# A two-layer graph network on 8 cores: layer norm 0 cut another way, the first bias sent through W2, all work orders rewritten

## The chip, the cores and the metric

One Trainium2 chip, all 8 of its cores. Each core runs the same program on its own eighth of the rows. The metric is the device time in microseconds of the slowest core; less is better.

## What is computed

A graph of 4096 nodes with 256 features; `adj` is a dense 4096 x 4096 matrix in float32. Two layers, each with a layer norm and a ReLU ahead of it and a residual around it:

```python
def _L0_gnn_ref(x, adj, W1, b1, W2, b2):
    h = x @ W1.T + b1
    h = h @ W2.T + b2
    A = adj + eye
    r_inv_sqrt = power(A.sum(axis=1), -0.5)
    return (r_inv_sqrt[:, None] * A * r_inv_sqrt[None, :]) @ h
def _L1_gnn_ref(x, adj, W, b):
    d_inv_sqrt = adj.sum(axis=1) ** (-0.5)
    return relu((d_inv_sqrt[:, None] * adj * d_inv_sqrt[None, :]) @ x @ W + b)
h = maximum(_layernorm(x), 0);  x = x + _L0_gnn_ref(h, adj, W1, b1, W2, b2)
h = maximum(_layernorm(x), 0);  x = x + _L1_gnn_ref(h, adj, W, b)
```

A layer norm subtracts the row's mean and divides by the root of its variance plus 1e-5. The hidden width of layer 0 is 128.

## The kernel before

The 4096 nodes are cut into 8 groups of 512. `adj` is read as 64 tiles (r, c), each 512 x 512 numbers or 1.05 MB; a core's own group is number 7 (`OWN`), since the inputs are rotated per core. Every core computes layer 0 for all 8 groups (so it reads the whole of `adj`, and nothing passes between cores), and layer 1 only for group 7 (the `own` steps, at the end).

**Layer 0.** `U[c]` is relu(layernorm(x[c])) @ W1.T + b1, scaled by the row factor d0[c], the degree of group c to the power -0.5. Row group r of the sum is the total over c of tile (r, c) times `U[c]`. d0[c] needs the row sums of all 8 tiles (c, 0..7), so a tile (r, c) with c < r can be multiplied when it comes (`row` steps), while one with c >= r must be kept or loaded once more until `U[c]` is ready (`col` steps, and `late` for c = 7). When a tile with c >= r first arrives, its row sums are taken either on VectorE (`sum`: it adds the tile up into `rsum`, which `fold` and `deg` turn into degrees) or on TensorE (`ones`: a product with the two-column `pick_one`). A step `ones`, `row`, `col` or `late` is 16 fp32 matmuls, which the trace counts as 32.

**Getting U.** For each group g: `x` is loaded (`x g`), VectorE takes `stats g` (BN_STATS, BN_AGGR), GpSimd turns them into scale and bias (`norm g`), ScalarE applies both with the ReLU (`relu0 g`, 4 instructions), TensorE transposes (`turn g`) and multiplies by W1 (`hidden g`), ScalarE copies the transpose out of PSUM in between (`turned0 g`), VectorE adds b1 (`ubias g`). After `deg g`: `degA g`, `pow0 g` (GpSimd), `d0 g`, `scaleU g` finish U.

**After layer 0.** For each row group: `lateadd`, `turn0`, `proj` (times W2), `x1` (residual), `stats2`, `norm2`, `relu`, `yhi`/`ylow` and at last `own` (24 fp32r matmuls, with the tiles (7, c) split into `ohi` on ScalarE and `olo`/`olov` on GpSimd and VectorE).

**What sets the order.** Each engine runs its steps strictly in the order of a table of text: `PE_ORDER`, `DVE_ORDER`, `ACT_ORDER`, `POOL_ORDER`, and `LOAD_ORDER` for SyncE, which issues all transfers into one queue. `t r c k` loads tile (r, c) into slot k of 18 (`tiles` 0 to 12, `more_tiles` 13 to 17); its transfer is issued only when every reader of the tile that was in the slot is done, and all later entries stand behind it. So an engine that waits holds back everything that is listed behind. `col` steps accumulate in PSUM banks 4 and 5, which the `add` step (VectorE) must have read before the next `col` starts. The slots 14 to 17 hold the early `x` groups first.

Of the kernel before, what the change touches and what calls it, by code (L numbers as in the profile page):

```python
# [43 lines left out]

PE_ORDER = """
ones 0 4, turn 0, turn 1, ones 0 6, hidden 0, hidden 1, turn 2, deg 0, ones 1 2, turn 3, hidden 2, hidden 3
row 1 0, turn 4, col 0 0, hidden 4, ones 1 6, turn 5, deg 1, hidden 5, row 2 0, turn 6, col 1 1, hidden 6
col 0 1, row 2 1, turn 7, hidden 7, deg 2, row 3 0, col 2 2, row 3 1, col 1 2, row 3 2, col 0 2, deg 3
row 4 0, row 4 1, col 3 3, row 4 2, col 2 3, row 4 3, col 1 3, deg 4, col 0 3, row 5 0, col 4 4, row 5 1
col 3 4, row 5 2, col 2 4, row 5 3, col 1 4, row 5 4, col 0 4, deg 5, row 6 0, row 6 1, col 5 5, row 6 2  # L50
col 4 5, row 6 3, col 3 5, row 6 4, col 2 5, row 7 0, col 1 5, row 6 5, col 0 5, deg 6, row 7 1, row 7 2
col 6 6, row 7 3, col 5 6, row 7 4, col 4 6, row 7 5, col 3 6, row 7 6, col 2 6, deg 7, col 1 6, col 0 6
late 0, late 2, turn0 0, late 3, proj 0, turn0 2, late 4, proj 2, turn0 3, late 6, proj 3, turn0 4, late 1
proj 4, turn0 6, late 5, turn0 1, proj 6, late 7, proj 1, turn0 5, own 0, proj 5, turn0 7, own 2, own 3
proj 7, own 4, own 6, own 1, own 5, own 7
"""
DVE_ORDER = """
sum 0 0, sum 0 1, sum 0 2, stats 0, sum 0 3, stats 1, sum 0 5, stats 2, stats 3, sum 0 7, ubias 0, ubias 1
fold 0, sum 1 1, degA 0, stats 4, d0 0, sum 1 3, scaleU 0, ubias 2, stats 5, ubias 3, sum 1 4, sum 1 5
add 0 0, d1 0, ubias 4, sum 1 7, fold 1, sum 2 2, degA 1, stats 6, d0 1, ubias 5, stats 7, scaleU 1, sum 2 3  # L60
sum 2 4, sum 2 5, ubias 6, d1 1, add 1 1, add 0 1, sum 2 6, sum 2 7, fold 2, sum 3 3, ubias 7, degA 2, d0 2
scaleU 2, sum 3 4, d1 2, add 2 2, sum 3 5, sum 3 6, add 1 2, sum 3 7, fold 3, add 0 2, degA 3, sum 4 4, d0 3
scaleU 3, d1 3, sum 4 5, add 3 3, sum 4 6, add 2 3, sum 4 7, fold 4, sum 5 5, add 1 3, degA 4, d0 4, add 0 3
scaleU 4, d1 4, sum 5 6, add 4 4, sum 5 7, fold 5, add 3 4, add 2 4, sum 6 6, add 1 4, sum 6 7, degA 5, fold 6
add 0 4, d0 5, scaleU 5, d1 5, add 5 5, sum 7 7, add 4 5, add 3 5, add 2 5, add 1 5, add 0 5, degA 6, fold 7
d0 6, scaleU 6, d1 6, add 6 6, add 5 6, add 4 6, add 3 6, add 2 6, degA 7, d0 7, scaleU 7, add 1 6, d1 7
add 0 6, lateadd 0, olov 2 1, lateadd 2, lateadd 3, x1 0, stats2 0, lateadd 4, x1 2, stats2 2, lateadd 6, x1 3
stats2 3, lateadd 1, ylow 0, x1 4, stats2 4, x1 6, lateadd 5, ylow 2, lateadd 7, stats2 6, x1 1, ylow 3
olov 3 0, ylow 4, stats2 1, x1 5, stats2 5, ylow 6, olov 4 1, olov 6 0, x1 7, olov 6 1, olov 1 0, stats2 7
ylow 1, olov 5 0, ylow 5, olov 5 1, olov 7 0, ylow 7  # L70
"""
ACT_ORDER = """
relu0 0, relu0 1, turned0 0, turned0 1, relu0 2, relu0 3, turned0 2, acc 0, turned0 3, relu0 4, relu0 5
turned0 4, turned0 5, acc 1, relu0 6, turned0 6, relu0 7, turned0 7, acc 2, acc 3, acc 4, acc 5, acc 6, acc 7
ohi 0 0, ohi 0 1, ohi 2 0, ohi 2 1, b2a 0, turned 0, b2a 2, turned 2, b2a 3, turned 3, b2a 4, relu 0, turned 4
yhi 0, relu 2, yhi 2, turned 6, b2a 6, relu 3, turned 1, yhi 3, b2a 1, relu 4, turned 5, b2a 5, ohi 3 0, yhi 4
relu 6, turned 7, ohi 3 1, ohi 4 0, b2a 7, yhi 6, ohi 4 1, ohi 6 0, ohi 6 1, ohi 1 0, relu 1, ohi 1 1, yhi 1
relu 5, ohi 5 0, yhi 5, ohi 5 1, relu 7, ohi 7 0, yhi 7, ohi 7 1
"""
POOL_ORDER = """  # L80
norm 0, norm 1, norm 2, norm 3, pow0 0, pow1 0, norm 4, loop 0, norm 5, pow0 1, pow1 1, norm 6, loop 1, norm 7
pow0 2, pow1 2, loop 2, pow0 3, pow1 3, loop 3, pow0 4, pow1 4, loop 4, pow0 5, pow1 5, loop 5, pow0 6, pow1 6
loop 6, pow0 7, pow1 7, loop 7, olo 0 0, olo 0 1, ds 0, olo 2 0, b2 0, ds 2, ds 3, b2 2, b2 3, ds 4, norm2 0
norm2 2, ds 6, b2 4, ds 1, norm2 3, b2 6, norm2 4, ds 5, b2 1, ds 7, norm2 6, b2 5, olo 3 1, olo 4 0, b2 7
norm2 1, norm2 5, olo 1 1, norm2 7, olo 7 1
# [21 lines left out]
def build_program():  # L107
# [20 lines left out]
    for steps, together in ((pe_steps, [("own",)]), (dve_steps, [("stats", "stats2"), ("lov", "olov"), ("add",)]),  # L128
                            (act_steps, [("hi", "ohi")]), (pool_steps, [("norm", "norm2"), ("lo", "olo")])):
        grouped = [kind for kinds in together for kind in kinds]  # L130
        for kinds in together + [(kind,) for kind in {step[0] for step in steps} if kind not in grouped]:
            nth.update(count(steps, *kinds))
# [3 lines left out]
    turned_cols = [step[1:] for step in pe_steps if step[0] == "colT"]
    turned_rows = sorted({r for r, _ in turned_cols})
    turned_groups = sorted({c for _, c in turned_cols})
    plain_adds = [step for step in dve_steps if step[0] == "add" and step[1:] not in turned_cols]
# [732 lines left out]
```

## Time and profile before

| | |
|---|---|
| median of 3 runs | 401.63 us (401.42 to 402.25) |
| the profiled execution's own time | 401.48 us |
| its span, slowest core (core 2) | 399.6 us |
| spans of the 8 cores | 389.8 to 399.6 us |
| TensorE busy | 350.7 us (88%) |
| VectorE, ScalarE, GpSimd busy | 197.1, 89.2, 96.9 us |
| read from HBM | 96.27 MB, 242 GB/s over the span |

The span runs from the first to the last instruction of one core; the device time is about 2 us more. A busy TensorE is one that has a matmul in flight. The chain of work that ended last is 59% TensorE and 27% transfers.

### The profile page before, as it was taken

The page shows a single profiled execution, that of the slowest core. Times are in us where ns is not written, and L with a number is a line of the kernel's source. Part 1 is how long each engine was busy: PE and PEld are TensorE (multiplying, and loading weights), DVE is VectorE, ACT ScalarE, POOL GpSimd, SP SyncE. Part 2 cuts the span into 40 slices and gives each one's busy share as a digit, 9 for nine tenths or more (in the row PEclk, how much of TensorE's full clock was granted, in tenths as well). Part 3 has the DMA queues.
Part 4 walks back from the last instruction along what each step waited for, and adds up shares of the span by engine and source line. Part 5 has one row for each costly group of instructions (what it writes and reads, how often), then busy time and mean ns, then how long its engine had stood idle before and what let it go on. Part 6 is the DMA issues. An engine that isn't in the chain of part 4 may idle for free.

```text
span 399.6 us, 7464 instructions; the slowest of 8 cores (389.8 to 399.6 us)
## 1 busy us (share of the span) xinstructions
PE 350.7 (88%) x2736; PEld 337.4 (84%) x2736; DVE 197.1 (49%) x402; ACT 89.2 (22%) x154; POOL 96.9 (24%) x97
## 2 busy tenths in 40 slices
...
GB/s 203 228 338 340 334 352 332 339 291 313 293 328 323 349 327 339 343 340 337 332 315 265 341 344 351 298 227 257 212 103 279 41 84 78 55 53 2 0 0 53
DMA packets 15731, 97.27 MB, mean 243 GB/s; under 512 B 1744, under 2 KB 2896, under 8 KB 5072
## 3 DMA queue, kind: packets, MB, share of 16 engines
...
q14 instruction: 13, 0.11, 0.1%
HBM read 96.27 MB, written 0.52 MB: 242 GB/s over the span
## 4 chain that ended last, share of the span: by engine, by line
PE 59%; DMA 27%; DVE 6%; SPq 3%; issue 3%; POOL 1%; ACT 0%; DVEq 0%; POOLq 0%; ACTq 0%
PE ps L710 45%; DMA tiles<-adj 21%; DMA more_tiles<-x 7%; PE ps L831 4%; PE ps L833 4%; PE ps L832 4%; PE ps L815 2%; SPq L381 2%; DVE xs L583 1%; DVE stats L480 1%; SPq L350 1%; DVE rsum L512 1%; PE ps L775 1%; DVE mean_neg L487 1%; PE ps L804 1%
## 5 line engine op out<-in xcount | busy, mean ns | idle before, releaser
L710 PE MATMUL ps<-U,tiles 128*128 128x129 f32 (+1 forms) x1536 | 178.8, 277 | 8.5 <-DVE acc L559 4.5
L710 PEld LDWEIGHTS ps<-U,tiles 128*128 128x128 f32 x1536 | 176.0, 193 | 9.6 <-issue 9.6
L559 DVE TENSOR_TENSOR acc<-acc,ps 128x258 f32<-128x258 f32 x56 | 23.2, 422 | 92.5 <-PE ps L710 92.4
L710 PE MATMUL ps<-U,more_tiles 128*128 128x129 f32 (+1 forms) x512 | 61.4, 279 | 4.3 <-DVE acc L559 3.6
L710 PEld LDWEIGHTS ps<-U,more_tiles 128*128 128x128 f32 x512 | 59.9, 195 | 4.6 <-issue 4.6
L439 POOL TENSOR_TENSOR power<-degree,half_neg 128x4 f32<-128x4 f32 x8 | 8.9, 1116 | 201.3 <-DVE degree L532 201.3
L649 ACT ACTIVATE acc<-ps 128x520 f32<-128x520 f32 x8 | 4.8, 604 | 189.1 <-DVE degree L532 189.1
L710 PE MATMUL ps<-pick_one,tiles 128*128 128x2 f32 (+1 forms) x128 | 17.3, 288 | 28.2 <-DMA tiles<-adj 28.2
L710 PEld LDWEIGHTS ps<-pick_one,tiles 128*128 128x128 f32 x128 | 17.0, 217 | 28.2 <-issue 28.1
L512 DVE TENSOR_TENSOR rsum<-rsum,tiles 128x1024 f32<-128x1024 f32 x17 | 20.8, 1224 | 24.3 <-DMA tiles<-adj 24.2
L831 PE MATMUL ps<-hi,Yparts 128*128 128x512 f32 x64 | 25.4, 396 | 0.2 <-DVE Yparts L594 0.2
L833 PE MATMUL ps<-low,Yparts 128*128 128x512 f32 x64 | 24.9, 390 | 0.0
L832 PE MATMUL ps<-hi,Yparts 128*128 128x512 f32 x64 | 24.9, 390 | 0.0
L513 DVE TENSOR_TENSOR rsum<-rsum,tiles 128x1024 f32<-128x1024 f32 x17 | 21.7, 1278 | 1.8
L619 ACT ACTIVATE hY<-more_tiles,ln_bias,ln_scale 128x256 f32<-128x256 f32 x32 | 16.6, 589 | 23.5 <-POOL ln_bias L418 23.4
L464 POOL TENSOR_TENSOR xs<-xs,rsum 128x1024 f32<-128x1024 f32 x8 | 19.6, 2452 | 4.9 <-DMA xs<-x 2.7
L451 POOL TENSOR_TENSOR low<-tiles,hi 128x1024 fp32r<-128x1024 f32 x7 | 16.9, 2424 | 14.0 <-ACT hi L658 14.0
L413 POOL TENSOR_TENSOR ln_scale<-var_eps,half_neg 128x4 f32<-128x4 f32 x8 | 9.1, 1134 | 38.9 <-DVE var_eps L488 38.9
L658 ACT ACTIVATE hi<-tiles 128x1024 fp32r<-128x1024 f32 x16 | 16.5, 1051 | 6.7 <-PE ps L833 6.7
L619 ACT ACTIVATE hY<-xs,ln_bias,ln_scale 128x256 f32<-128x256 f32 x32 | 16.5, 588 | 2.2 <-POOL ln_bias L418 1.1
L755 PE MATMUL ps<-W1s,turned 128*128 128x128 f32 x96 | 14.9, 320 | 1.8 <-ACT turned L644 1.8
L668 ACT ACTIVATE rsum<-b2s,ds 128x256 f32<-128x256 f32 x32 | 13.6, 496 | 10.6 <-POOL ds L458 9.9
...
## 6 DMA issues: line engine op xcount, KB each, us to landing
...
W1s<-W1t SPq DMA_DIRECT2D x1, 128.0 KB, 13.3
...
```

Of the source, the lines that this page charges most:

```text
L451: nc.gpsimd.tensor_tensor(low_half, tile, hi[:, high_of(g, half)[0]].bitcast(F32), ALU.subtract).then_inc(lo_ok, 1)
L464: nc.gpsimd.tensor_tensor(xs[:, i % X_RING], xs[:, i % X_RING], bias2, ALU.add).then_inc(x_b2, 1)
L512: then(nc.vector.tensor_tensor(rsum[:, :, :], rsum[:, :, :], tile[:, 0:2], ALU.add))
L513: last = nc.vector.tensor_tensor(rsum[:, :, :], rsum[:, :, :], tile[:, 2:4], ALU.add)
L559: nc.vector.tensor_tensor(acc[:, at, 0:COL_ONE], acc[:, at, 0:COL_ONE], ps[:, 4 + half, 0:2 * UW].rearrange("p (b n) -> p b n", b=2)[:, :, ...
L619: last = nc.scalar.activation(hY[:, k, b], src[:, b], ACT.Relu, bias=ln_bias[:, m % 2, b:b + 1], scale=ln_scale[:, m % 2, b:b + 1])
L658: nc.scalar.activation(hi[:, place], half_tile(stay[0], half)[0], ACT.Copy).then_inc(hi_ok, 1)
L710: last = nc.tensor.matmul(ps[:, bank, b * UW + cols.start:b * UW + cols.stop], tile[:, j, at:at + P], operand(j), start=opens and b == 0 a ...
L755: last = nc.tensor.matmul(ps[:, bank, b * HID:(b + 1) * HID], copy[:, b // 2, at:at + P], W1s[:, f], start=f == 0, stop=f == KF - 1)
L831: nc.tensor.matmul(ps[:, f, :], Yhi, high[:, j], start=first, stop=False)
L832: nc.tensor.matmul(ps[:, f, :], Ylo, high[:, j], start=False, stop=False)
L833: last = nc.tensor.matmul(ps[:, f, :], Yhi, low_half[:, j], start=False, stop=final)
```

## The change

1. **Layer norm 0.** VectorE takes only the sum of each row of `x` and the negative mean (`mean g`). ScalarE computes relu(x - mean) (`relu0 g`, with a bias and no scale), copies the product with W1 out of PSUM into U (`ucopy g`), and later overwrites x by (x - mean) squared and sums it (`sq g`). GpSimd makes 1/sqrt(variance + eps) from that sum (`norm g`), and VectorE multiplies it into the row factor of U (`scale0`, in `d0 g`). So the deviation is no longer needed ahead of `relu0`.
2. **First bias.** b1 is not added to U; `b1b` (GpSimd) and `bprep` (one TensorE matmul with W2) make b1 @ W2.T, and `badd` adds it to `b2s`.
3. **Buffers.** The early x goes into the ring of 3 buffers `xs` (`x g` for g >= 3 waits for `sq g-3`); all 18 slots hold tiles from the start. Hidden products use PSUM bank 6 alone (before: banks 6 and 4 in turn).
4. **Orders.** All five tables are new. 5 `ones` tiles instead of 4 and 31 `sum` steps instead of 32; 79 tile loads instead of 83 (15 tiles loaded twice, not 19). The 28 `row`, 28 `col`, 8 `late` and 8 `own` steps remain, in another order.

```diff
-X_SLOTS = GROUPS // 2
-SIDE_BANKS = (1, 3)
+BANK_H = 6
...
 LOAD_ORDER = """
-t 0 0 13, t 0 1 12, t 0 2 11, x 0, weights, t 0 3 10, x 1, t 0 4 9, t 0 5 8, x 2, t 0 6 7, x 3, t 0 7 0
-t 1 1 14, t 1 2 6, x 4, t 1 3 5, t 1 0 4, x 5, t 1 4 15, t 1 5 3, t 1 6 2, t 1 7 1, t 2 2 16, x 6, t 2 0 13
...
+x 0, t 0 7 17, x 1, t 0 6 16, t 0 3 15, weights, t 0 4 14, t 0 5 13, x 2, t 0 1 12, t 0 2 11, x 3, t 0 0 10
+t 1 5 9, t 1 1 8, x 4, t 1 0 7, t 1 2 6, x 5, t 1 7 5, t 2 3 4, x 6, t 1 3 3, t 1 4 2, t 1 6 1, t 2 6 0
...
         def early_x(g):
-            half = 2 * (g % 2)
-            return slot(SLOTS + MORE_SLOTS - X_SLOTS + g // 2)[:, half:half + 2].rearrange("p c (b f) -> p (c b) f", f=DF)
+            return xs[:, g % X_RING]
...
                 if kind == "x":
+                    if load[1] >= X_RING:
+                        sp.wait_ge(sq_ok, load[1] - X_RING + 1)
...
                 if kind == "norm":
-                    norm(g)
+                    pool.wait_ge(sq_ok, g + 1)
+                    then(nc.gpsimd.tensor_scalar(var0[:, g], square[:, g], 1.0 / DF, LN_EPS, ALU.mult, ALU.add))
+                    nc.gpsimd.tensor_tensor(rstd0[:, g], var0[:, g], half_neg[:, :], ALU.pow).then_inc(rstd0_ok, 1)
...
-                if kind == "stats":
-                    dve.wait_ge(x_in[g], 16)
-                    take_stats(g, early_x(g))
-                if kind == "ubias":
-                    if g == 0:
-                        dve.wait_ge(weights_in, 32)
-                    dve.wait_ge(u_ps, g + 1)
-                    nc.vector.tensor_tensor(U[:, blocks(g), 0:HID], ps[:, hidden_at(g)[0], :].rearrange("p (b n) -> p b n", b=QB),
-                                            b1s[:, :].unsqueeze(1).broadcast_to([P, QB, HID]), ALU.add).then_inc(ubias_ok, 1)
+                if kind == "mean":
+                    dve.wait_ge(x_in[g], 16)
+                    then(nc.vector.tensor_reduce(xsum[:, g], early_x(g), AXIS.X, ALU.add))
+                    nc.vector.tensor_scalar(mean0[:, g], xsum[:, g], -1.0 / DF, None, ALU.mult).then_inc(mean0_ok, 1)
...
                 if kind == "relu0":
+                    act.wait_ge(mean0_ok, g + 1)
                     if g >= 2:
                         act.wait_ge(turn_ps, 2 * (g - 1))
-                    relu_norm(g, g % 2, early_x(g), h0_ok)
+                    for b in range(QB):
+                        last = nc.scalar.activation(hY[:, g % 2, b], early_x(g)[:, b], ACT.Relu, bias=mean0[:, g, b:b + 1])
+                    last.then_inc(h0_ok, 1)
+                if kind == "sq":
+                    act.wait_ge(h0_ok, g + 1)
+                    for b in range(QB):
+                        last = nc.scalar.activation(early_x(g)[:, b], early_x(g)[:, b], ACT.Square, bias=mean0[:, g, b:b + 1],
+                                                    accum_out=square[:, g, b:b + 1])
+                    last.then_inc(sq_ok, 1)
...
+                if kind == "ucopy":
+                    act.wait_ge(u_ps, g + 1)
+                    nc.scalar.activation(U[:, blocks(g), 0:HID], ps[:, BANK_H, :].rearrange("p (b n) -> p b n", b=QB),
+                                         ACT.Copy).then_inc(ucopy_ok, 1)
...
+                if kind == "bprep":
+                    pe.wait_ge(weights_late, 64)
+                    pe.wait_ge(b1b_ok, 1)
+                    pe.wait_ge(turn_ok, 2 * GROUPS)
+                    nc.tensor.matmul(ps[:, PROJ_BANKS[0], 0:DF], b1b[:, :], W2s[:, :], start=True, stop=True
+                                     ).then_inc(bias_ps, 1)
```

In the tables the prediction speaks of these places: `ACT_ORDER` now has "relu0 4, ucopy 3, turned0 4, sq 3, relu0 5, ucopy 4, acc 0, sq 4"; `LOAD_ORDER` has `x 6` after `t 2 3 4`, and late in it "more, t 1 6 1, t 7 6 14, t 7 7 3"; `DVE_ORDER` has "sum 7 7, add 4 5, add 0 5", and `PE_ORDER` "deg 4, row 5 3, col 1 3, row 6 0". After the last `deg`, `PE_ORDER` had 2 `col` steps and now has 6.

The next rows show how the order of the instructions differs. First TensorE, from the first `deg` on, before: `pick_one,folded` is a `deg`, `pick_one,tiles` a `ones`, `ident,hY` a `turn`, `W1s` a `hidden`; `U` with 130 columns is a `row`, with 129 a `col`.

```order
L775 MATMUL ps<-pick_one,folded 128x2 x4
L710 MATMUL ps<-pick_one,tiles 128x130 x16
L701 MATMUL ps<-ident,hY 128x128 x8
L755 MATMUL ps<-W1s,turned 128x128 x8
L755 MATMUL ps<-W1s,xs 128x128 x8
L710 MATMUL ps<-U,tiles 128x130 x16
L701 MATMUL ps<-ident,hY 128x128 x8
L710 MATMUL ps<-U,more_tiles 128x129 x16
```

TensorE in the changed kernel, from its first `ones` tile to the first products with U:

```order
L665 MATMUL ps<-pick_one,more_tiles 128x130 x16
L656 MATMUL ps<-ident,hY 128x128 x8
L698 MATMUL ps<-W1s,turned 128x128 x8
L656 MATMUL ps<-ident,hY 128x128 x8
L665 MATMUL ps<-pick_one,more_tiles 128x2 x16
L698 MATMUL ps<-W1s,turned 128x128 x8
L656 MATMUL ps<-ident,hY 128x128 x8
L724 MATMUL ps<-pick_one,folded 128x2 x4
L698 MATMUL ps<-W1s,turned 128x128 x8
L665 MATMUL ps<-U,tiles 128x129 x16
L665 MATMUL ps<-U,tiles 128x130 x16
L665 MATMUL ps<-pick_one,tiles 128x130 x16
```

Before, a third `ones` tile, `turn 3` and `hidden 2` and `3` stand between the first `deg` and the first `row`. In the changed kernel `turn 4` stands ahead of the first `deg` and only `hidden 4` between it and the first product with U; two `ones` tiles are done by then, and three follow after the first `row`.

VectorE before, from the `fold` of row group 0 to the `scaleU` of group 0:

```order
L519 TENSOR_TENSOR folded<-rsum 128x512
L509 TENSOR_TENSOR rsum<-more_tiles 128x1024
L532 TENSOR_SCALAR degree<-ps 128x4 x2
L480 BN_STATS stats<-more_tiles 128x6 x4
L483 BN_AGGR mv<-stats 128x2 x4
L487 TENSOR_SCALAR mean_neg<-mv 128x4
L488 TENSOR_SCALAR var_eps<-mv 128x4
L538 SCALAR_TENSOR_TENSOR U<-degree,power 128x4
L512 TENSOR_TENSOR rsum<-rsum,tiles 128x1024
L513 TENSOR_TENSOR rsum<-rsum,tiles 128x1024
L547 TENSOR_TENSOR U<-U 128x4x128
```

The same stretch of VectorE in the changed kernel, two steps earlier on:

```order
L448 TENSOR_REDUCE xsum<-xs 128x4
L449 TENSOR_SCALAR mean<-xsum 128x4
L460 TENSOR_TENSOR rsum<-rsum,tiles 128x1024
L461 TENSOR_TENSOR rsum<-rsum,tiles 128x1024
L467 TENSOR_TENSOR folded<-rsum 128x512
L457 TENSOR_TENSOR rsum<-tiles 128x1024
L474 TENSOR_SCALAR degree<-ps 128x4 x2
L480 SCALAR_TENSOR_TENSOR U<-degree,power 128x4
L483 TENSOR_TENSOR scale<-U,rstd 128x4
L491 TENSOR_TENSOR U<-U,scale 128x4x128
```

The work on x4 (BN_STATS before, TENSOR_REDUCE now) has moved from between `degA 0` and `d0 0` to ahead of the last `sum` and the `fold` of row group 0, and nothing stands between `degA 0` and `scaleU 0` any more.

## Rows read from the trace of the kernel before

**Rows 1.** The page: span, TensorE's busy time, GB/s in 40 slices of 10 us.

```profile
span 399.6 us, 7464 instructions; the slowest of 8 cores (389.8 to 399.6 us)
...
PE 350.7 (88%) x2736; PEld 337.4 (84%) x2736; DVE 197.1 (49%) x402; ACT 89.2 (22%) x154; POOL 96.9 (24%) x97
...
GB/s 203 228 338 340 334 352 332 339 291 313 293 328 323 349 327 339 343 340 337 332 315 265 341 344 351 298 227 257 212 103 279 41 84 78 55 53 2 0 0 53
```

**Rows 2.** The waits of TensorE: engine, line, waited for; us, times, longest.

```profile
PE ps L710 <- DMA tiles<-adj: 30.4, 4, 28.2
PE ps L710 <- DVE acc L559: 8.0, 3, 4.1
...
PE ps L710 <- DVE acc L571: 1.7, 1, 1.7
```

**Rows 3.** Timeline of TensorE: start, us, what, [idle before <- releaser].

```profile
28.16 6.18 PE L710 MATMUL ps<-pick_one,tiles 128*128 128x130 f32 x32 [28.16 <-DMA tiles<-adj]
...
51.04 1.04 PE L701 MATMUL ps<-ident,hY 128*128 128x128 f32 x8
51.92 1.95 PE L755 MATMUL ps<-W1s,turned 128*128 128x128 f32 x16
...
55.70 3.82 PE L710 MATMUL ps<-U,tiles 128*128 128x130 f32 x32
...
92.61 6.35 PE L710 MATMUL ps<-U,tiles 128*128 128x129 f32 x32 [4.14 <-DVE acc L559]
...
106.17 0.95 PE L775 MATMUL ps<-pick_one,folded 128*128 128x2 f32 x8
...
135.75 21.70 PE L710 MATMUL ps<-U,tiles 128*128 128x130 f32 x192 [1.26 <-DMA tiles<-adj]
...
224.10 5.45 PE L710 MATMUL ps<-U,more_tiles 128*128 128x129 f32 x32 [3.56 <-DVE acc L559]
...
291.09 0.95 PE L775 MATMUL ps<-pick_one,folded 128*128 128x2 f32 x8
```

**Rows 4.** Windows: each engine's busy us, granted clock (PEclk), DMA share, GB/s.

```profile
core 2: us, PE busy (x) PEld busy (x) DVE busy (x) ACT busy (x) POOL busy (x), PEclk, DMA share, GB/s
...
88.50:92.60 4.10, 0.00 (x0) 0.02 (x1) 3.73 (x7) 1.04 (x3) 0.00 (x0) 0.81 1.00 314
92.60:95.00 2.40, 2.39 (x11) 2.40 (x12) 0.20 (x1) 0.00 (x0) 0.00 (x0) 0.50 1.01 369
99.00:130.00 31.00, 29.15 (x259) 28.72 (x257) 22.07 (x27) 1.69 (x3) 4.12 (x3) 1.00 0.94 309
```

**Rows 5.** Timeline of VectorE, where tiles and x arrive and U gets ready.

```profile
41.03 1.23 DVE L512 TENSOR_TENSOR rsum<-rsum,tiles 128x1024 f32<-128x1024 f32 x1 [1.05 <-DMA tiles<-adj]
...
49.66 1.40 DVE L480 BATCH_NORM_STATS2 stats<-more_tiles 128x6 f32<-128x256 f32 x4 [1.89 <-DMA more_tiles<-x]
...
54.86 0.69 DVE L547 TENSOR_TENSOR U<-U 128x512 f32<-128x512 f32 x1
...
68.88 1.23 DVE L512 TENSOR_TENSOR rsum<-rsum,tiles 128x1024 f32<-128x1024 f32 x1 [1.23 <-DMA tiles<-adj]
...
109.28 0.69 DVE L547 TENSOR_TENSOR U<-U 128x512 f32<-128x512 f32 x1 [0.17 <-DVE U L538]
...
126.15 1.23 DVE L512 TENSOR_TENSOR rsum<-rsum,more_tiles 128x1024 f32<-128x1024 f32 x1 [3.31 <-DMA more_tiles<-adj]
...
222.39 1.23 DVE L509 TENSOR_TENSOR rsum<-tiles 128x1024 f32<-128x1024 f32 x1 [11.99 <-DMA tiles<-adj]
```

**Rows 6.** Groups by line and shape: busy us, mean ns, idle before.

```profile
L619 ACT ACTIVATE hY<-more_tiles,ln_bias,ln_scale 128x256 f32<-128x256 f32 x32 | 16.6, 589 | 23.5 <-POOL ln_bias L418 23.4
...
L668 ACT ACTIVATE rsum<-b2s,ds 128x256 f32<-128x256 f32 x32 | 13.6, 496 | 10.6 <-POOL ds L458 9.9 <-POOL xs L464 0.7
...
L619 ACT ACT_TABLE_LOAD x1 | 1.3, 1283 | 21.0 <-POOL ln_bias L418 21.0
```

**Rows 7.** The tiles' transfers, time from issue to landing.

```profile
DMA to landing us min/median/max: 4.6/9.8/27.9
```

More of the change, by code:

```diff
@@ L51 @@
[L51 to L55, printed above, removed]
+turn 0, hidden 0, turn 1, hidden 1, ones 0 5, turn 2, hidden 2, turn 3, ones 0 7, hidden 3, turn 4, deg 0
@@ L56 @@
+col 1 6, col 3 5, row 7 5, col 5 5, row 7 0, col 4 6, deg 7, col 6 6, col 4 4, col 0 6, bprep, col 1 5, late 0
+col 3 6, late 2, turn0 0, late 3, turn0 2, proj 0, turn0 3, late 4, proj 2, late 6, turn0 4, proj 3, col 5 6
+turn0 6, proj 4, late 1, proj 6, late 5, turn0 1, own 0, proj 1, late 7, turn0 5, own 2, proj 5, own 3
+turn0 7, own 4, proj 7, own 6, own 1, own 5, own 7
 """
 DVE_ORDER = """
-sum 0 0, sum 0 1, sum 0 2, stats 0, sum 0 3, stats 1, sum 0 5, stats 2, stats 3, sum 0 7, ubias 0, ubias 1
@@ L59 @@
[L59 to L63, printed above, removed]
@@ L75 @@
[L75 to L78, printed above, removed]
+relu0 0, turned0 0, relu0 1, ucopy 0, turned0 1, sq 0, sq 1, ucopy 1, relu0 2, turned0 2, sq 2, ucopy 2
@@ L79 @@
+ohi 1 0, ohi 1 1, ohi 5 0, relu 5, yhi 5, ohi 5 1, relu 7, ohi 7 0, yhi 7, ohi 7 1
 """
 POOL_ORDER = """
[L81 to L84, printed above, removed]
@@ L98 @@
+t 0 7 2, xa 3, t 7 7 9, t 3 7 2, t 7 4 4, xa 4, t 7 6 12, xa 6, xa 1, t 7 1 2, xa 5, xa 7
 """
-UNITS = ("ones", "row", "col", "colT", "late", "own")
+UNITS = ("ones", "row", "col", "late", "own")
 def steps_of(text):
```

307 lines of the change are left out of this document (132 added, 175 removed).

## The prediction

> **What bounds the kernel now.** I read the page first, then TensorE's waits, TensorE's timeline, VectorE's timeline for the moments at which transfers land, and the windows for the clock. The page shows TensorE busy for 350.7 of 399.6 us and HBM traffic of about 330 to 350 GB/s until 250 us [rows 1]. Of TensorE's idle time, 28.2 us is one wait at the very start for the first `ones` tile; waits for VectorE's `add` come to 8.0 us, for `lateadd` to 1.7 [rows 2]. So TensorE starts late and is then nearly dense. Two things set it back early: the 4.14 us gap ahead of 92.61, and what follows it, a `col` step that takes 6.35 us where six `row` steps take 21.70, or 3.6 each [rows 3]. The windows show why: after the gap the granted clock is 0.50, TensorE's lower level of 1.2 GHz, against 1.00 later on [rows 4].
>
> Behind these gaps stand transfers. I count the bytes ahead of a tile in the order of loads and set beside them the moment at which VectorE, waiting, starts on it: 10.7 MB at 41.03 us, 20.1 MB at 68.88, 37.9 MB at 126.15, 69.5 MB at 222.39 [rows 5]. That is 338 GB/s in the first stretch, 311 in the second, 328 in the third, 324 over all. In 99 to 130 us the transfer engines were 0.94 busy and moved 309 GB/s [rows 4]. So to about 130 us the kernel goes at the pace at which tiles land, and later at TensorE's. The 3.56 us gap ahead of 224.10 is the same once more: an `add` stood behind `sum 7 7`, whose tile landed at 222.39 [rows 3, 5].
>
> **Prices.** A tile step is 3.6 us, a `turn` 0.9 (51.04 to 51.92), a `hidden` 1.8, a `deg` 0.8 plus 0.15 of overlap [rows 3]. From the start of a `deg` to the end of its `scaleU`, with nothing between, is 3.8 us: 106.17 to 109.28 + 0.69 [rows 3, 5]; with `scale0` added I take 4.0. A `sum` is two instructions of 1.23 us, an opening one a single such [rows 5].
>
> **What is removed, added, moved.**
>
> *Work of TensorE.* One more `ones` tile, 3.6 us, and `bprep`, one matmul, below 0.5. Everything else is the same work: +4.1 us.
>
> *Layer norm on VectorE.* `mean` replaces BN_STATS, BN_AGGR and two small ones. No row shows TENSOR_REDUCE; by its neighbours it lies between BN_STATS' 1.40 for the same data and twice 1.23; I take 1.5 with the small one behind it. VectorE's early time doesn't end a wait except where it stands in line, so the price matters only ahead of `fold 0`. `ubias` goes to ScalarE.
>
> *ScalarE.* `relu0` loses one pointer operand. A row with one such operand and the same shape (L668) takes 496 ns against 589 [rows 6], so I take 1.8 us for four instead of 2.1. `sq` is new; no row has a Square with a sum. I bound it below by 496 ns each and above by twice 589, and take 0.52, or 2.1 us a group. It is hidden by the wait for transfers as long as `sq g` ends before the bytes ahead of `x g+3` have landed, since SyncE holds every later load for it. The tightest is `sq 3`: in ScalarE's line it stands behind `relu0 4` and `turned0 4`, and so behind x4's landing. By the walk below `turn 4` is done at 54.0; the two copies of `turned0 4` (512 elements each, so somewhat above L668's 0.5 for 256) and the squares bring `sq 3` to 57 or 58 us, while 18.0 MB stand ahead of `x 6` and land at 41.0 + 7.3 / 0.338 = 62.6. So 4.6 us of cover.
>
> *Transfers.* Four tiles fewer in all, 4.2 MB, but late ones; up to `deg 4` the new order needs 1.1 MB more than the old (47.4 instead of 46.3 MB). This gives nothing early and about 12 us of slack at the end of the loads, which is worth only what transfer waits there are after 160 us (3.56 us).
>
> *The early order.* TensorE no longer has to wait for a `ones` tile to begin; transposes and hidden products go into the time before U0. But U0 itself comes no sooner: `mean 4` now stands ahead of `sum 0 0` and `fold 0`, and `turn 4` ahead of `deg 0`. x4 has 13.3 MB up to it in both orders, and VectorE got it at 49.66 before [rows 5]. So: mean to 51.2, relu0 to 53.1, turn to 54.0, `deg 0` at 54.1, U0 at 58.1. Before, U0 was there at 54.86 + 0.69 = 55.5 [rows 5].
>
> **The sum.** From 58.1 on I walk TensorE's order. `col 0 0`, `row 1 0`, `ones 2 3`, `turn 5`: 69.8. `ones 1 4` needs 20.6 MB, 70.3. With it, `hidden 5`, `turn 6`: 76.6. `deg 1` needs `sum 1 6` (21.7 MB at 73.5, 2.5 for the sum, 0.7 the fold): 76.8. Then `ones 2 6`, `hidden 6` and five tile steps: about 101. `deg 2` needs 30.6 MB, landed at 99.9, and 3.3 of sum and fold: 103.2. So TensorE is some 2 us early there, and the late U0, a slow-clock start at 58 (2.6 us by the 6.18 against 3.6 of the first step [rows 3]) and small waits vanish in that; the tile sets the time. Next `turn 7` and eight steps, 133.7; `deg 3` needs 41.1 MB (130.9) and 3.3: 134.2. `hidden 7` and five steps: `deg 4` at 154.8, its tiles at 149.6 + 3.3 = 152.9, so from here TensorE leads. 30 steps and two `deg`: `deg 7` at 265.2. Before, `deg 7` stood at 291.09 and the end came 108.5 us later [rows 3]; 1.7 of it was a wait [rows 2] that the looser order of `lateadd` should fill; to it come 4 more `col` steps (14.4) and `bprep` (0.5). End: 265.2 + 121.7 = 386.9 us.
>
> That takes 338 GB/s throughout. At the pace seen before (311 GB/s from 68.88 on, then 328) the 41.1 MB land at 135.9, `deg 3` is at 139.2 and the end at 391.9. Why the pace fell there I can't read off; in part loads waited for their slot (share 0.94), and the new order has places as tight (`t 3 2 5` goes only after `sum 3 6`). I take 390.0, nearer the measured pace. The device time is 1.9 us above the span in the profiled execution and its 401.48 is 0.15 below the median; so 392.0 us, 2.4% faster.
>
> **The rivals.**
>
> *ScalarE becomes the early bound* (0.13). For it: seven `sq` and seven `relu0` fill some 27 us of the stretch from 30 to 80 us, and the copies come on top. Against it: 4.6 us of cover at `x 6`. With `sq` at its upper bound (1.18 each) four groups cost 10.6 us more, of which 6 pass the cover and move every load behind: 398. A page's rule leads the same way by another mechanism: if Square needs another table than Relu and Copy, every change between them loads one. Here one load, 1.28 us, served Relu and Copy for the whole run [rows 6]; up to `sq 3` there would be five changes, 6.4 us, which pass the cover by 1.8: about 394 to 396, and I give it 0.04 of the 0.13. The Trainium skill, ScalarE: Activation LUTs, section "Table sets: the hidden batching unit", says that functions come in sets, that cheap ones such as relu and copy are in every set, and that a switch of sets is a load. By its section "What ACT_TABLE_LOAD costs" a switch is about 2.66 us with the drain, and by that figure the five changes would be 13.3 us and the time near 401.
>
> *The late stage gives part back* (0.12). `add 4 5` stands behind `sum 7 7`, and its tile has 74.2 MB up to it: landed at 228.9 at 338 GB/s, at 237 at 324, while `col 0 5` wants the `add` at about 233. Likewise the slots 13 and 16 are now read until `col 4 4` and `col 0 6`, so `ohi` can't start before about 276; before the `own` steps that leaves some 48 us. Each us missed goes to the end: 395 to 399.
>
> *Slower* (0.11): the loads starve. Every transfer of rows 2 to 4 is issued on the release of a slot by a step a few us back, and a transfer takes at least 4.6 us, 9.8 in the median [rows 7]. If the queue runs dry between them, the pace falls. The 74.2 MB up to `sum 7 7` decide: at 310 GB/s from 41 us on they land at 246 instead of by 233, 13 us late, and the gain is gone; below this the kernel is slower (at 300 GB/s, 253, or 409 us). For it, 309 GB/s was seen over 31 us [rows 4]; against it, the whole before, with fewer slots for tiles, held 324.
>
> *No gain* (0.04): the walk's early slack is used up elsewhere and the time stays within 0.2% of 401.63, which is about what a measurement of this kernel can tell.
>
> **Numbers.** The forecast has 0.60, its own range 388 to 395. The range of 387 to 401 takes in ScalarE and the late stage and leaves out the slower case and the last of the fast end. Faster by over 0.2%: 0.84; within: 0.04; slower: 0.12.
>
> **What the changed profile would show.** TensorE's first matmul near 13 us instead of 28, and a first product with U at about 58, not sooner. `deg 1`, `2`, `3`, `4`, `7` at 77, 103 to 106, 134 to 139, 155 to 160, 265 to 270. One table load. No gap of 4 us on TensorE after 60 us and no clock of 0.5 there. A Square of about 0.5 us. TensorE's busy time up by some 4 us. The forecast is wrong if SyncE waits long for `sq`, if the tile of `sum 7 7` lands after 235, or if the `own` steps have gaps.

## The result, and the profile after

The changed kernel takes 405.29 us in the median of 8 runs (403.27 to 407.88), the kernel before 401.88 in the runs beside it: a ratio of 1.0097, 95% interval 1.0071 to 1.0123. It is 1.0% slower, where 392.0 us and faster was forecast. (All ratios here are of executions outside the chip's slower state, and can differ in the third digit from the quotient of the medians.) The profiled execution took 403.27 us, with a span of 401.7.

First the page: span, busy times, TensorE's granted clock in 40 slices of 10 us, and traffic.

```profile
span 401.7 us, 7531 instructions; the slowest of 8 cores (391.4 to 401.7 us)
...
PE 367.8 (92%) x2770; PEld 353.9 (88%) x2770; DVE 185.5 (46%) x336; ACT 106.3 (26%) x226; POOL 101.3 (25%) x100
...
PEclk9999559757999999999999999999999999999999
...
GB/s 218 322 339 328 334 253 279 337 328 102 282 321 333 338 344 339 340 340 307 329 345 336 306 268 360 56 378 95 157 153 163 1 167 201 91 18 0 0 2 53
```

Against [rows 1]: TensorE is busy for 17.1 us more, though the change adds some 4 us of work to it. The clock row says where: between 40 and 100 us it reads 5, 5, 9, 7, 5, 7. And the traffic falls to 102 GB/s in the slice of 90 to 100 us, where it was 313.

TensorE's waits have got small, apart from those of the start.

```profile
PE ps L656 <- ACT hY L578: 11.9, 2, 9.2
PE ps L698 <- DMA b1s<-b: 7.5, 1, 7.5
PE ps L656 <- ACT U L594: 2.9, 3, 1.0
PE ps L665 <- DVE acc L507: 2.0, 1, 2.0
```

The change did what it says: the 28.2 us wait for the first `ones` tile and the 8.0 us for `add` [rows 2] have become 2.0 us for `add`, the waits of the first 41 us, and some of about one us. TensorE lost time while it was busy. Its timeline (start, us, what, idle before):

```profile
40.40 1.82 PE L656 MATMUL ps<-ident,hY 128*128 128x128 f32 x8 [2.64 <-ACT hY L578]
42.01 6.82 PE L665 MATMUL ps<-pick_one,more_tiles 128*128 128x2 f32 x32
48.69 3.76 PE L698 MATMUL ps<-W1s,turned 128*128 128x128 f32 x16
53.40 1.94 PE L656 MATMUL ps<-ident,hY 128*128 128x128 f32 x8 [0.94 <-ACT U L594]
55.13 1.71 PE L724 MATMUL ps<-pick_one,folded 128*128 128x2 f32 x8
56.70 3.76 PE L698 MATMUL ps<-W1s,turned 128*128 128x128 f32 x16
60.25 7.69 PE L665 MATMUL ps<-U,tiles 128*128 128x129 f32 x64
67.78 3.74 PE L665 MATMUL ps<-pick_one,tiles 128*128 128x130 f32 x32
71.35 1.04 PE L656 MATMUL ps<-ident,hY 128*128 128x128 f32 x8
72.22 4.59 PE L665 MATMUL ps<-pick_one,tiles 128*128 128x2 f32 x32
76.68 3.76 PE L698 MATMUL ps<-W1s,turned 128*128 128x128 f32 x16
81.38 1.94 PE L656 MATMUL ps<-ident,hY 128*128 128x128 f32 x8 [0.94 <-ACT U L594]
83.12 1.71 PE L724 MATMUL ps<-pick_one,folded 128*128 128x2 f32 x8
84.68 6.96 PE L665 MATMUL ps<-pick_one,tiles 128*128 128x2 f32 x32
91.51 3.76 PE L698 MATMUL ps<-W1s,turned 128*128 128x128 f32 x16
95.06 3.78 PE L665 MATMUL ps<-U,tiles 128*128 128x129 f32 x32
...
113.51 1.02 PE L724 MATMUL ps<-pick_one,folded 128*128 128x2 f32 x8 [0.35 <-DVE folded L467]
```

A `ones` step has two shapes. Its moving operand is `pick_one` with two columns (128x2) when it adds to a bank that is in use, and 130 columns when it opens one: those at 42.01, 72.22 and 84.68 are narrow, the one at 67.78 is wide. The first and the last of the narrow ones take 6.82 and 6.96 us, the one at 72.22, in which the clock fell, 4.59, and the wide one 3.74. And the steps behind a narrow one take twice the prices of [rows 3]: `hidden` 3.76 against 1.95, `turn` 1.94 against 1.04, `deg` 1.71 against 0.95. The windows show the granted clock (PEclk, the third column from the end):

```profile
core 6: us, PE busy (x) PEld busy (x) DVE busy (x) ACT busy (x) POOL busy (x), PEclk, DMA share, GB/s
...
42.00:53.00 11.00, 10.45 (x49) 10.15 (x48) 6.93 (x7) 2.81 (x7) 0.00 (x0) 0.50 1.00 339
53.00:60.00 7.00, 6.60 (x31) 6.63 (x32) 1.45 (x6) 3.30 (x11) 2.45 (x3) 0.50 0.67 226
60.00:77.00 17.00, 17.00 (x140) 17.00 (x139) 15.63 (x15) 7.31 (x20) 3.02 (x2) 0.90 0.97 298
77.00:95.00 18.00, 17.05 (x80) 16.79 (x80) 5.35 (x11) 4.12 (x12) 6.55 (x7) 0.50 0.87 302
95.00:98.00 3.00, 3.00 (x28) 3.00 (x27) 2.15 (x3) 0.00 (x0) 0.00 (x0) 0.97 0.00 0
98.00:113.00 15.00, 15.00 (x136) 14.97 (x134) 6.95 (x8) 4.16 (x13) 0.00 (x0) 1.00 0.77 236
```

From 77 to 95 us TensorE is busy for 17.05 of 18 us and has 0.50, its lower level of 1.2 GHz, all the time. The clock read 1.00 up to 74 us, within the narrow step at 72.22, and 0.50 from 75 us on, with no wait ahead of it; it was back with the next product with U, at 95.06. Ahead of the narrow step at 42.01 it had fallen already: it read 0.77 from 40 to 41 us and 0.50 from 41 us on, behind the wait of 2.64 us. The transfers stand still from 95 to 98 us: their slots are not free, since TensorE is late in reading them. `deg 2` waits then for a tile that could only be issued at 102.5 us (VectorE started on it at 109.94). It stands at 113.5 us, where the forecast had 103.2.

### The profile page after: what moved, and what is told of

The parts are those of the page before. It is cut to its first block, busy times and chain, and to the rows that moved or that the text cites. A ratio compares the mean times of both kernels' runs of the same rounds, so it can differ in the third digit from the quotient of the medians.

```text
span 401.7 us, 7531 instructions; the slowest of 8 cores (391.4 to 401.7 us)
## 1 busy us (share of the span) xinstructions
PE 367.8 (92%) x2770; PEld 353.9 (88%) x2770; DVE 185.5 (46%) x336; ACT 106.3 (26%) x226; POOL 101.3 (25%) x100
## 4 chain that ended last, share of the span: by engine, by line
PE 73%; DMA 11%; DVE 7%; issue 4%; ACT 2%; SPq 1%; POOL 0%; DVEq 0%; ACTq 0%; POOLq 0%
PE ps L665 55%; PE ps L698 6%; DMA tiles<-adj 6%; DMA b1s<-b 4%; PE ps L766 2%; DVE low L546 2%; PE ps L656 2%; DMA more_tiles<-adj 2%; PE ps L782 2%; PE ps L724 2%; PE ps L784 2%; PE ps L783 2%; DVE Yparts L540 1%; DVE stats L433 1%; PE ps L753 1%
## 5 line engine op out<-in xcount | busy, mean ns | idle before, releaser
L665 PE MATMUL ps<-U,tiles 128*128 128x129 f32 (+1 forms) x1632 | 186.8, 275 | 1.2 <-DMA tiles<-adj 0.9
L665 PEld LDWEIGHTS ps<-U,tiles 128*128 128x128 f32 x1632 | 185.3, 192 | 2.0 <-issue 1.7
L665 PE MATMUL ps<-U,more_tiles 128*128 128x129 f32 (+1 forms) x416 | 48.3, 275 | 2.0 <-DVE acc L507 2.0
L665 PEld LDWEIGHTS ps<-U,more_tiles 128*128 128x128 f32 x416 | 47.3, 191 | 2.2 <-issue 2.2
L698 PE MATMUL ps<-W1s,turned 128*128 128x128 f32 x128 | 26.6, 392 | 9.4 <-DMA b1s<-b 7.5
L698 PEld LDWEIGHTS ps<-W1s,turned 128*128 128x128 f32 x128 | 24.8, 297 | 10.4 <-issue 10.4
L656 PE MATMUL ps<-ident,hY 128*128 128x128 f32 x64 | 12.7, 366 | 14.7 <-ACT hY L578 11.9
L656 PEld LDWEIGHTS ps<-ident,hY 128*128 128x128 f32 x64 | 10.5, 191 | 15.7 <-issue 15.7
L578 ACT ACTIVATE hY<-xs,mean 128x256 f32<-128x256 f32 x32 | 13.6, 497 | 29.4 <-DVE mean L449 29.4
L448 DVE TENSOR_REDUCE xsum<-xs 128x4 f32<-128x1024 f32 x8 | 9.7, 1217 | 19.7 <-DMA xs<-x 19.7
## 6 DMA issues: line engine op xcount, KB each, us to landing
Wl1s<-Wl SPq DMA_DIRECT2D x1, 256.0 KB, 10.3
```

The costliest lines, as they stand in the source:

```text
L656: last = nc.tensor.transpose(ps[:, bank, at:at + P], src[:, 2 * half + b, f * P:(f + 1) * P], ident[:, :])
L665: last = nc.tensor.matmul(ps[:, bank, b * UW + cols.start:b * UW + cols.stop], tile[:, j, at:at + P], operand(j), start=opens and b == 0 a ...
L698: last = nc.tensor.matmul(ps[:, BANK_H, b * HID:(b + 1) * HID], turned[:, b // 2, at:at + P], W1s[:, f], start=f == 0, stop=f == KF - 1)
```

## The experiments

The theory after this result: **narrow `ones` tiles on the stretch that bounds the kernel bring the clock down or keep it down, and with it double the steps near them.** The rivals: ScalarE's squares bound the early part; the transfers starve by themselves, because of the tight slots; the fifth `ones` tile is simply too much work.

**All `ones` tiles wide.** The 130 columns are `pick_one`'s whole width; the added columns are zero, so the result is the same.

```diff
-cols = slice(COL_D0 if kind == "ones" and not opens else 0, UW)
+cols = slice(0, UW)
```

> The changed kernel, with every ones tile multiplied over all 130 columns (the added columns are zeros; before, only the tile that opens a row group had them). Theory A, the clock: in the changed kernel the granted clock falls to 0.5 during the two-column ones tiles and TensorE then does turn, hidden and ones steps at twice their time, just where it is the bound (43 to 60 and 73 to 95 us). Wide tiles cost about the same at full clock (3.6 against 3.5 us); with them the clock stays near 1.0 from 60 us on, deg 1 comes at 77 to 79 instead of 83, deg 2 at 103 to 107 instead of 113, and the time is 393 to 398 us. Rival B, the short waits between turn, turned0 and hidden bring the clock down, whatever the ones tiles are: the clock stays at 0.5 in 77 to 95 us and the time within 1 us of the changed kernel's 404 to 405. Rival C, the loads that wait for ScalarE's squares are the bound: the clock is mended, but deg 2 stays after 110 us and the time above 402.

395.22 us, ratio 0.9826 (0.9776 to 0.9876). One line turns 1.0% slower into 1.7% faster. Windows of this kernel (columns as above):

```profile
53.00:60.00 7.00, 7.00 (x38) 7.00 (x39) 4.54 (x10) 3.71 (x13) 3.46 (x4) 0.58 1.01 339
60.00:77.00 17.00, 16.05 (x145) 15.89 (x144) 13.32 (x13) 7.30 (x22) 2.01 (x1) 1.00 1.01 341
77.00:95.00 18.00, 18.00 (x163) 18.00 (x162) 10.17 (x17) 4.91 (x16) 6.71 (x7) 1.00 0.96 333
```

And the step of tile (2, 6), which took 6.96 us in the change:

```profile
77.71 3.82 PE L665 MATMUL ps<-pick_one,tiles 128*128 128x130 f32 x32
```

Between 77 and 95 us TensorE does 163 matmuls instead of 80, in as much busy time, and the transfers don't stand still. So starving of its own is excluded on this stretch: the same slots in the same order give 333 to 341 GB/s. Some of the clock's fall is left around 53 us, where TensorE had idled for 4.35 us ahead of `turn 4`.

**The same edit in the kernel before.**

> The kernel before, with the same edit: both narrow ones tiles multiplied over 130 columns. Theory A: its two narrow tiles (0 6 and 1 6) are each followed by a stretch at a granted clock of about 0.56 (39 to 43 and 72 to 78 us); these 2 to 4 us come back at deg 1, but tiles are waited for at deg 2 and 3, so 0 to 3 us of them reach the end: 399 to 402 us. Rival B: no change in clock or time.

402.5 us, ratio 1.0001 (0.9973 to 1.0028). The clock is mended there too: the two `hidden` behind the first of its narrow tiles, 3.35 and 2.30 us long before, take 1.95 each. But the time stays, where the theory had 399 to 402 us. So the edit is no gain by itself: it gives back what the new order had put on the path.

**Which tiles.** Wide only in (1, 4) and (2, 6), or only in (0, 7):

```diff
-cols = slice(COL_D0 if kind == "ones" and not opens else 0, UW)
+cols = slice(COL_D0 if step == ("ones", 0, 7) else 0, UW)
```

> The changed kernel with two of its three narrow ones tiles made wide, (1, 4) and (2, 6); (0, 7) stays narrow. By the clock theory (0, 7) slows 42 to 60 us (its own 6.8 instead of 3.7 us, hidden 3, turn 4, deg 0, hidden 4), which brings the first product with U to about 60, but the walk has some 2 us of slack there and deg 2 waits for a tile: deg 2 at 102 to 106 and a time within 2 us of e1_wide's 395.2, so 395 to 398. If the clock's loss simply adds up over the tiles, a third of the 10 us would be missing: 398.5.

> The complement: only (0, 7) is wide, (1, 4) and (2, 6) stay narrow. By the clock theory the loss sits in 73 to 95 us, where TensorE is the bound: granted clock about 0.5 there again, deg 2 at 108 to 113 and a time of 401 to 405. If the early tile had started it all, it would be near e1_wide's 395.

Ratios 0.9878 (0.9849 to 0.9907) and 1.0003 (0.9976 to 1.0029), with `deg 2` at 102.95 and 111.05 us. The low clock goes exactly where the narrow tiles still are. With only (0, 7) narrow:

```profile
42.00:53.00 11.00, 10.05 (x47) 9.79 (x48) 6.74 (x7) 2.31 (x5) 0.00 (x0) 0.50 1.00 344
...
77.00:95.00 18.00, 17.69 (x159) 17.72 (x160) 9.11 (x17) 5.54 (x18) 6.08 (x7) 1.00 1.00 334
```

With only (0, 7) wide:

```profile
42.00:53.00 11.00, 9.01 (x64) 8.85 (x63) 8.72 (x10) 3.74 (x8) 0.00 (x0) 0.81 1.01 347
...
77.00:95.00 18.00, 17.05 (x89) 16.79 (x88) 6.38 (x11) 4.12 (x12) 6.54 (x7) 0.55 0.71 249
```

The two tiles after U0 carry 2.2% of the time (1.0097 to 0.9878), the one ahead of it 0.9% alone (1.0097 to 1.0003) and 0.5% beside them (0.9878 to 0.9826), which is within the intervals. At (0, 7) the narrow tile doesn't start the fall, it keeps the clock down: the second measurement of the wide version with `add 4 5` and `add 0 5` first (further down) has the same fall at the same wait, but there the clock was back within the wide tile: 0.50 from 44 to 46 us, 0.94 from 46 to 48.

```profile
43.91 4.86 PE L665 MATMUL ps<-pick_one,more_tiles 128*128 128x130 f32 x32
```

**One `ones` tile fewer.** All narrow as in the change, but (2, 6) is summed on VectorE (`ones 2 6` gone, `sum 2 6` ahead of `sum 2 5`).

> The changed kernel with narrow ones tiles, but four instead of five: tile (2, 6) is summed on VectorE (sum 2 6 ahead of sum 2 5) and not on TensorE. Theory A: the tile ran at half clock for 6.96 us directly ahead of hidden 6 and col 1 1; without it deg 2 comes 5 to 7 us sooner (107 to 109) and the time is 397 to 400 us. If the fifth ones tile costs only its plain work, the gain is 3.5 us at most: 401 to 402.

400.23 us, ratio 0.9954 (0.9926 to 0.9982): 1.4% less than the change, more than the 3.7 us of a tile at full clock is (0.9%), if not by much, since the two intervals leave the 1.4% uncertain by some 0.4. The time is 0.2 us above the 397 to 400 expected. `deg 2` comes at 107.95. The granted clock from 77 to 95 us is 0.64 instead of 0.50.

**x 6 earlier, with wide tiles.** `sq 3` ahead of `relu0 4` on ScalarE.

```diff
-relu0 3, turned0 3, relu0 4, ucopy 3, turned0 4, sq 3, relu0 5
+relu0 3, turned0 3, sq 3, relu0 4, ucopy 3, turned0 4, relu0 5
```

> e1_wide, and in ScalarE's order sq 3 stands ahead of relu0 4 instead of behind turned0 4, so that the load of x 6 and all behind it goes out at about 46 us instead of 58. Theory: in the changed kernel the transfers ran at 0.67 of their time in 53 to 60 us; once TensorE is fast enough, these 3 us matter: deg 2 up to 3 us sooner than in e1_wide, 1 to 3 us off the time. Rival: other waits (for slots that TensorE releases) set the pace of the loads, and it is equal to e1_wide within 0.5 us.

397.74 us, ratio 0.9882 (0.9821 to 0.9944), no gain over 0.9826; the 1 to 3 us that the theory had did not come. Its profile has a longer late wait behind `sum 7 7`:

```profile
240.26 8.83 PE L665 MATMUL ps<-U,more_tiles 128*128 128x129 f32 x64 [4.32 <-DVE acc L507]
```

**x 6 earlier, with narrow tiles.** In the change, the share of the transfers was 0.67 from 53 to 60 us: the slow `turn 4` held `turned0 4`, this `sq 3`, and this `x 6`, issued at 58.06. Was that dry queue a second way in which the clock cost time?

> The changed kernel with its narrow ones tiles, and sq 3 ahead of relu0 4 on ScalarE, so that x 6 is issued near 52 us instead of at 58.06, where the transfers then stood at a share of 0.67 (53 to 60 us). It tells how the slow clock costs time. Theory 1 (the 10 us are TensorE's own doubled steps from 42 to 98 us; x 6 is a side loss): 403 to 405 us against 405.3, and ratio 1.003 to 1.009. Theory 2 (the slow turn 4 holds turned0 4, this sq 3, this x 6, and the dry queue is the larger part): 400 us or less, ratio below 0.998.

409.36 us, on a chip where the kernel before took 405.81: ratio 1.0093 (1.006 to 1.0126), as before the edit (1.0097). Its windows:

```profile
53.00:60.00 7.00, 6.05 (x30) 5.79 (x29) 1.64 (x4) 1.79 (x3) 0.17 (x1) 0.50 1.02 342
...
77.00:95.00 18.00, 17.05 (x84) 16.79 (x84) 6.47 (x11) 4.12 (x12) 5.02 (x6) 0.52 0.76 267
95.00:98.00 3.00, 3.00 (x16) 3.00 (x15) 1.37 (x2) 0.00 (x0) 1.52 (x2) 0.50 0.00 0
```

The queue is full from 53 to 60 us, and what it gains there it stands idle later, since the slots wait for TensorE. So the gap in the transfers at 53 to 60 us is not what costs; TensorE's own doubled steps are left.

**The wait behind `sum 7 7`.** The wide version, with `add 4 5` and `add 0 5` ahead of it on VectorE.

```diff
-sum 7 7, add 4 5, add 0 5
-fold 7
+add 4 5, add 0 5
+sum 7 7, fold 7
```

> e1_wide, and on VectorE sum 7 7 stands behind add 4 5 and add 0 5 instead of ahead of them. In e1_wide and in the changed kernel TensorE waits 2.0 us there (the add stands behind a sum whose tile has not landed), and the step after it takes 1.7 us more. Theory: both go, 2 to 4 us off e1_wide: 391.5 to 393.5. Rival: the load of (7, 0) waits for sum 7 7 and now goes out later, row 7 5 or row 7 0 wait for their tiles, and the time is equal to e1_wide's.

> e7_wide_sum77, and tile (2, 6) summed on VectorE (four ones tiles). It takes 3.6 us of work from TensorE. Since deg 2 and deg 3 wait for tiles in the wide kernels, it gives nothing up to there if the transfers are the bound: equal to e7_wide_sum77 within 1 us. If TensorE's work is the bound, 3.6 us less.

> The base of the two kernels beside it, unchanged, on the same chip: 394 us by its first measurement (393.93), so that the two are compared with it and not with another chip's figure.

The first gave 393.93 us, 0.9805 (0.9772 to 0.9837), and 392.74, 0.9776 (0.9747 to 0.9805), when measured again. With only four `ones` tiles as well it is 0.9802 (0.9776 to 0.9828), the same: at full clock the fifth tile costs nothing measurable. In the wide version the wait was

```profile
235.34 9.03 PE L665 MATMUL ps<-U,more_tiles 128*128 128x129 f32 x64 [2.04 <-DVE acc L507]
```

and it is gone from the timeline in this one. By the ratios the gain is 0.2 to 0.5%, within the intervals, so it is likely but not shown.

**U0 sooner.** On top of that, `deg 0` ahead of `turn 4` on TensorE, and `mean 4` behind `fold 0` on VectorE.

> The same version, with deg 0 ahead of turn 4 on TensorE, and mean 4 behind fold 0 on VectorE, so that U0 comes some 3 us sooner. Theory (once the ones tiles are wide, transfers set the pace from 60 to 160 us): no gain, 393 to 395 us; deg 1 and deg 2 stand at 76 to 77 and 101 to 103 as before. Rival (the late U0 is what makes TensorE late): 2 to 3 us faster, 391 us.

0.9783 (0.9752 to 0.9814) beside 0.9776: nothing. `deg 0` comes at 47.66 instead of 52.40, but then `turn 4` has to wait for 2.82 us, and `deg 2` stands at 102.32 as without it (102.35), set by its tile.

```profile
47.66 1.02 PE L724 MATMUL ps<-pick_one,folded 128*128 128x2 f32 x8 [1.16 <-DVE folded L467]
...
102.32 1.02 PE L724 MATMUL ps<-pick_one,folded 128*128 128x2 f32 x8 [0.69 <-DVE folded L467]
```

**ScalarE's cover.** On the version of the wait behind `sum 7 7`, each Square taken twice, the extra one into spare buffers that nothing reads; and each Square cut to 32 of 256 numbers, which leaves out most of the variance.

```diff
+act.wait_ge(sq_ok, g)      # for g > 0
...
+nc.scalar.activation(extra[:, b], early_x(g)[:, b], ACT.Square, bias=mean0[:, g, b:b + 1],
+                     accum_out=spare[:, g, b:b + 1])
```

> The version with wide ones tiles and add 4 5, add 0 5 ahead of sum 7 7, in which ScalarE takes every Square with its sum a second time, into spare buffers that nothing reads, so that a group's squares take some 5.4 us instead of 2.0 to 2.7. It measures the cover that the prediction gave ScalarE. Clock theory, with ScalarE covered as the prediction had it (4.6 us of cover ahead of x 6): sq 3 ends at 58 to 59 instead of 55.5 us, still ahead of the landing of the bytes before x 6, and the ratio to the kernel before stays at 0.978 to 0.982 (393 to 394.5 us). Rival, ScalarE is a second bound close behind: each group holds the loads or the next relu0 by 2 to 3 us, and the time is 397 or more.

> The version with wide ones tiles and add 4 5, add 0 5 ahead of sum 7 7, in which each Square takes 32 of the 256 numbers of a row (so the variance is wrong; only the time counts), which takes some 1 us of ScalarE from each group. The doubled squares cost 6 us, so ScalarE has little cover; this asks whether the squares at their own length already cost something. Theory (at their own length they are just covered: transfers had a share of 0.99 in 28 to 42 us and 1.01 in 53 to 60): no change, ratio 0.976 to 0.981. Rival (ScalarE is the early bound already, and the prediction's price of nothing for it was wrong): ratio 0.970 or less, 3 us faster.

Doubled: 400.16 us, 0.9978 (0.9951 to 1.0005), 7 to 8 us slower than the version without; the theory's expectation missed and the rival's held. Cut short: 0.9776 (0.9746 to 0.9806), no change. So the squares cost nothing at their length, and a great deal at twice it. Windows of the doubled version:

```profile
28.00:42.00 14.00, 10.11 (x61) 9.77 (x62) 8.53 (x9) 12.82 (x46) 1.23 (x2) 0.94 0.81 274
...
31.00:35.00 4.00, 4.00 (x28) 4.00 (x27) 1.37 (x2) 3.91 (x17) 1.23 (x2) 1.00 0.37 99
...
61.00:63.00 2.00, 1.84 (x16) 1.87 (x17) 1.89 (x4) 1.34 (x6) 1.07 (x2) 1.00 0.26 84
```

The queue runs dry twice, each time around the moment at which SyncE, held by the squares, issued an `x`. `x 3` (held by `sq 0`) went out at 32.43 us instead of 29.86, and `x 6` (held by `sq 3`) at 61.98 instead of 55.52:

```profile
32.43 0.33 SPq L326 DMA_DIRECT2D xs<-x  x1
...
61.98 0.33 SPq L326 DMA_DIRECT2D xs<-x  x1
```

The second is ahead of the 62.6 us at which, by the prediction, the bytes before `x 6` have landed, and still too late, with the queue dry from 61 us on.

## Why the prediction was wrong

| us | the walk | after | wide | wide, adds first |
|---|---|---|---|---|
| `deg 0` | 54.1 | 55.1 | 52.0 | 52.4 |
| `deg 1` | 76.8 | 83.1 | 76.9 | 76.0 |
| `deg 2` | 103.2 | 113.5 | 101.8 | 102.4 |
| `deg 3` | 134.2 | 144.6 | 134.7 | 135.1 |
| `deg 4` | 154.8 | 165.3 | 155.3 | 155.8 |
| `deg 7` | 265.2 | 278.8 | 269.8 | 266.9 |
| end of the span | 386.9 | 401.7 | 393.8 | 390.7 |

(The walk at 338 GB/s; each column is the slowest core of one profiled execution, the last one that of the second measurement.)

**The step that failed** is the prices of the walk: 3.6 us for a tile step, 0.9 for a `turn`, 1.8 for a `hidden` and 0.8 for a `deg`, all at the upper clock, with one "slow-clock start at 58" of 2.6 us that was to vanish in 2 us of slack at `deg 2`. It expected no clock of 0.5 after 60 us; the trace has 0.50 from 77 to 95. Measured from the narrow (1, 4) on: `ones 1 4` cost 0.85 us more than a wide tile, `hidden 5` and `hidden 6` 1.8 each, `turn 6` 0.9, `deg 1` 0.8, `ones 2 6` 3.2, together 9.3 us; U0's first product was at 60.25 against 57.03 in the wide version, 3.2 more. The sum is 12.5, and `deg 2` comes 11.7 us later than in the wide version. Against the walk it is 10.3 late, keeps this to `deg 4` (10.5), loses 3.1 more up to `deg 7` (2.0 of it the wait behind `sum 7 7`) and 1.2 in the late stage: 386.9 + 14.8 = 401.7.

The rows that could have warned stand in the kernel before, which has two narrow `ones` tiles of its own. I had only the wide one at 28.16 [rows 3], and took the 0.50 of [rows 4] for the sequel of the 4.14 us gap alone:

```profile
35.92 3.63 PE L710 MATMUL ps<-pick_one,tiles 128*128 128x2 f32 x32
39.42 3.35 PE L755 MATMUL ps<-W1s,turned 128*128 128x128 f32 x16
...
66.69 3.63 PE L710 MATMUL ps<-pick_one,tiles 128*128 128x2 f32 x32
```

The narrow tile itself went at the full clock, but from 40 to 43 us the clock read 0.50, with no wait ahead of it, and the `hidden` there took 3.35 us instead of 1.95. Behind the second tile it read 0.50 from 72 to 75 us. Ahead of 77 us in the change there is no gap like that of 4.14 us either. The Trainium skill, TensorE: Matmul & The Clock Gate, section "HAM oscillation — how this bites in real kernels", tells of a clock that falls when TensorE waits for transfers between short bursts. The fall around 53 us in the wide version, after 4.35 us of idling, agrees with it. The one from 77 to 95 us in the change does not, with TensorE busy for 17.05 of 18 us; there the measurement decides.

**Right by its mechanism:** with wide tiles the walk's moments up to `deg 4` hold within 1.4 us except for `deg 0`, which is 2.1 early, and the pace is the 338 GB/s that it assumed (333 to 341). So the layer norm's recut, the new bias path and the order of the loads together do up to `deg 4` what the forecast said, and the whole gives 392.7 to 393.9 us once the clock and the late wait are mended, near the 392.0 forecast for the change itself. That nearness is partly luck. The forecast took the span at 390.0 and not at the walk's 386.9, for transfers slower than 338 GB/s, and these did not come: at the slow pace `deg 3` was to be at 139.2, and it is at 134.7 and 135.1. The mended span of 390.7 (last column) lost its 3.8 us against the walk elsewhere: 1.0 up to `deg 4`, 0.7 more up to `deg 7`, 2.1 in the late stage.

**ScalarE's prices:** 1.70 us for four `relu0` (forecast 1.8); a Square 0.50 plus a read of its accumulator:

```profile
55.93 0.50 ACT L583 ACTIVATE xs<-xs,mean 128x256 f32<-128x256 f32 x1
56.33 0.19 ACT L583 ACTIVATION_READ_ACCUMULATOR xs<-xs,mean 128x1 f32 x1
```

2.0 us a group against 2.1. `sq 3` was done at 58.0 us, where 57 to 58 was forecast, but only since its `turn 4` went at half the clock; in the wide version it was done at 54.9. There was one table load of 1.28 us in the whole run, so the rival of changing tables is out. The sentence that Relu and Copy are in every set, of the Trainium skill, ScalarE: Activation LUTs, section "Table sets: the hidden batching unit", fits this; the one load served Square as well.

**ScalarE's cover of 4.6 us was mis-sized,** though this cost nothing. The prediction set the issue of `x 6` against the landing of the 18.0 MB ahead of it, and put that at 62.6 us, counted on from 10.7 MB at 41.03 us in the kernel before. The changed kernel moved them sooner:

```profile
0.00:58.00 58.00, 34.77 (x182) 33.16 (x183) 22.58 (x25) 25.78 (x67) 5.59 (x15) 0.85 0.95 310
```

310 GB/s over 58 us are 18.0 MB; the wide version with the adds first, at 301 to 304 GB/s, has them by about 59. So the landing was put 3.5 to 4.6 us too late, which is most of the cover or all of it. In the change `x 6`, issued at 58.06, came when the queue was already running dry (12 GB/s from 58 to 60 us). In the wide versions it was issued at 54.92 to 55.52, and there the transfers went on. And the prediction called `sq 3` the tightest and didn't look at `x 3`, where the doubled squares first emptied the queue. The rival of a bound by ScalarE was thus nearer than its 0.13 said; it did not happen.

**The late stage:** the wait behind `sum 7 7` came, 2.0 us, as that rival had it, and was small beside the rest. The tile of `sum 7 7` was there at 244.57 us, past the 235 that the prediction had named as a sign of being wrong, and at 233.64 in the wide version; TensorE was late as well, so the wait is 2.0 us in both. From `deg 7` to the end it took 122.9 us, against the walk's 121.7.

**The slower case** (loads that starve) ends where the result is, and its signs are there: 0 GB/s from 95 to 98 us, and the tile of `sum 7 7` at 244.57 us, where this rival had 246. But it was sized by a pace of 300 to 310 GB/s that the loads would have by themselves, and the wide version, with 233.64 us for the same tile, shows that they don't: TensorE's lateness empties the queue.

Not tried: the layer norm's recut without the new orders. So how the gain divides between these two parts stays open. Why the clock falls with two columns and not with 130 is not settled by these runs; they show only that it follows the shape.
